# The middle tile of a 160-key attention window: 32 keys stacked four times in 128 rows, one full-height matmul per entry

## The chip, the cores and the metric

The kernel runs on one core of a Trainium2 chip. Its metric is the device time of one execution in microseconds. Matmuls run on TensorE (PE in the rows; PEld is its weight load, which fetches the stationary operand), element-wise work on VectorE (DVE), activations and plain copies on ScalarE (ACT), additions of the bias and the mask on GpSimd (POOL); SyncE (SP) issues the transfers.

## What is computed

A gated cross-attention layer and a gated feed-forward layer over two batches of 512 tokens, all in fp32. The change lies in the attention, of which this is the core:

```
q = (layernorm(x) @ Wq)          # 2 batches, 512 queries, 32 heads of 128
k = (ctx @ Wk);  v = (ctx @ Wv)  # 1024 keys
score = einsum('bqhd,bkhd->bhqk', q, k) / sqrt(128) + bias
score = where(mask, score, -inf)
probs = softmax(score)
ctx_out = einsum('bhqk,bkhd->bqhd', probs, v)
x = x + tanh(g_xattn) * (ctx_out @ Wo)
```

With these inputs the mask leaves, in each batch, keys that fit in a window of 160 of the 1024 (the kernel finds the window at run time and takes its "tight" branch). Only those 160 keys per batch are computed.

## The kernel before

**Two terms for every fp32 number.** Matmul operands are split into a high part, which is the number as TensorE's one-pass fp32r format holds it, and a low part, the rest. A product then takes three matmuls in one sum: high x high, high x low, low x high (`PASSES`, line 52). ScalarE makes each high part with a copy (`copy`, line 2653), VectorE each low part with a subtraction (`less`, line 1024).

**One head after another.** The 32 heads are written out in Python (`run_tight`), each engine has its own straight program for a head, and semaphores tie them. On TensorE a head `g` (`head`, line 2254) is, in this order: eight score tiles of 128 queries x 160 keys (`scores`), each followed by three of the 24 matmuls of V (`v_mms`); `fill(0)`, the 24 matmuls of the next head's K; `turn_v`, which transposes V; `turn_p` for tiles 0, 1 and 2, which transposes the probabilities; `fill(1)`, 24 matmuls of the next head's Q, 512 columns each; `pv` for tiles 0, 1 and 2, the product of probabilities and V; `fill(2)`, 24 more matmuls of the next head's Q. So all that ScalarE and VectorE do between the transposes and `pv` lies beside `fill(1)`. In the last head there is no next head, and the fills are transposes of the feed-forward weights (`turn_n`, line 2288, split by `take_n`); after it come three sweeps over all heads of the output projection, and the feed-forward part.

**Three tiles for 2 x 160 keys.** The 160 keys of a batch are 128 and 32. Tile 0 holds the 128 of batch 0, tile 2 the 128 of batch 1. Tile 1, the middle one, holds both batches' 32, each twice: rows 0 to 31 and 32 to 63 are batch 0, rows 64 to 95 and 96 to 127 are batch 1. In V the first copy of each is the high part and the second the low part (the two `less` of 32 rows at line 1412), so one matmul over 64 rows gives high x and low x at once. A batch's 64 rows write to that batch's own PSUM bank (`head_ps` for batch 0, `out_ps` for batch 1), so tile 1 takes one matmul of 64 rows per batch, once with the probabilities' high part and once with their low part: four in all (lines 2247 to 2251). Tiles 0 and 2 take three full ones each.

**Names.** `vT` is V as the projection leaves it, keys along the columns, with the 32 columns repeated; `V_TURNED` is the PSUM bank of its transpose, `v_n` the split V, `probs_mid` the repeated 32 columns of the probabilities, `P_BANKS` the PSUM banks of their transposes, `pT_n` their split form. A wait for `pT_lo` and `v_lo` stands ahead of `pv`.

Of the kernel before, what the change touches and what calls it, by code (L numbers as in the profile page):

```python
# [37 lines left out]
F32R = mybir.dt.float32r  # L38
# [4 lines left out]
P = 128  # L43
BANK = 512
KB = 1024
# [5 lines left out]
HI, LO = 0, 1  # L51
# [4 lines left out]
def program(nc, x, ctx_in, bias, mask, g_xattn, g_ffn, Wq, Wk, Wv, Wo, ffn_Wq, ffn_Wr, ffn_keys, ffn_values,  # L56
# [23 lines left out]
    KW = 160  # L80
# [7 lines left out]
    TT = TK // P  # L88
    GRAIN = 32
# [88 lines left out]
    v_n = at("v_n", part(VV, 0, 3), [P, 2, TT, DH], F32R)  # L178
    bias_n = at("bias_n", (VV[0] + 3 * KB, 6 * KB), [P, T, KW])
# [80 lines left out]
    with ExitStack() as stack:  # L260
# [43 lines left out]
        V_TURNED = score_half[0]  # L304
        N_TURN, N_QUERY, N_MISC = proj_ps, head_ps, out_ps
# [693 lines left out]
        def _(dve):  # L999
# [363 lines left out]
            def attend_tight():  # L1363
# [44 lines left out]
                def v_all(g):  # L1408
                    dve.wait_ge(v_hi, g + 1)
                    for b in range(B):  # L1410
                        low = slice((2 * b + 1) * TAIL, (2 * b + 2) * TAIL)
                        less(v_n[low, HI, 1, :], V_TURNED[low, P:2 * P], v_n[low, HI, 1, :])
                    turned_v = V_TURNED[:, 0:TK].rearrange("p (t d) -> p t d", d=DH)
                    less(v_n[:, LO, 0:TT:2, :], turned_v[:, 0:TT:2, :], v_n[:, HI, 0:TT:2, :]).then_inc(v_lo, 1)

                def pT_tile(g, n):
                    dve.wait_ge(pT_hi, TT * g + n + 1)
                    less(pT_n[:, n, LO, :], P_BANKS[n][:, :], pT_n[:, n, HI, :]).then_inc(pT_lo, 1)
# [407 lines left out]
        def _(pe):  # L1826
# [347 lines left out]
            def attend_tight():  # L2174
# [54 lines left out]
                def turn_v(g):  # L2229
                    pe.wait_ge(vT_sb, g + 1)  # L2230
                    pe.wait_ge(score_sb, T * g + T - 1)
                    turn_blocks(V_TURNED, [vT[:, k * P:(k + 1) * P] for k in range(TT)]).then_inc(v_turned, 1)
# [7 lines left out]
                def pv(g, n, first):  # L2240
# [6 lines left out]
                    passes = ((HI, HI), (HI, LO)) if n == 1 else PASSES  # L2247
                    for a, h in passes:
                        for b, rows in (((0, slice(0, P)),), ((0, slice(0, KS - P)), (1, slice(KS - P, P))), ((1, slice(0, P)),))[n]:
                            mm = pe.matmul(PV_BANKS[b][:, :], v_n[rows, a, n, :], pT_n[rows, n, h, :],  # L2250
                                           start=(n == b and (a, h) == passes[0]), stop=(n == b + 1 and (a, h) == passes[-1]))
# [392 lines left out]
        def _(act):  # L2644
# [259 lines left out]
            def attend_tight():  # L2904
# [28 lines left out]
                def vT_all(g):  # L2933
                    act.wait_ge(v_ps, g + 1)
                    act.wait_ge(v_turned, g)
                    copy(vT[:, P:2 * P].rearrange("p (b r k) -> p b r k", b=B, k=TAIL),
                         turn_ps[0][:, P:P + B * TAIL].rearrange("p (b k) -> p b k", k=TAIL).unsqueeze(2).to_broadcast((P, B, 2, TAIL)))
# [398 lines left out]
```

## Time and profile before

| | before |
|---|---|
| median of 3 runs | 1303.01 us |
| the runs | 1302.81, 1303.01, 1308.21 us |
| the profiled execution, its own time | 1308.22 us |
| its span from first to last instruction | 1306.4 us |
| TensorE busy | 1243.4 us, 95% of the span |
| VectorE, ScalarE, GpSimd busy | 732.5, 557.3, 190.5 us |
| mean granted TensorE clock | 0.981 of 2.4 GHz |

The 32 heads take the time from about 69 us to 853 us; the profiled execution is one of the longer ones. A busy share says how long an engine had an instruction in hand, and of TensorE, whose matmuls overlap, little else; the distance from the start of one matmul to the start of the next is what it costs.

### The profile page before, as it was taken

What the parts mean: (1) busy time and instruction counts of PE and PEld (TensorE: products, weight loads), DVE (VectorE), ACT (ScalarE), POOL (GpSimd) and SP (SyncE); (2) the same over time, 40 slices, a digit from 0 to 9 for tenths busy, and PEclk for the clock granted to TensorE, in tenths of its full rate; (3) what the DMA queues carried; (4) which work ended last, traced back from release to release, by engine and by line L of the source; (5) the groups of instructions that cost most, each with busy time, mean ns of one, the idle gap of its engine ahead of it and who ended that gap; (6) DMA issues with size and microseconds to landing.
All of it is one profiled execution on the core that took longest, in us unless ns stands there. A gap on an engine that the chain in (4) does not pass through costs nothing.

```text
span 1306.4 us, 19557 instructions
## 1 busy us (share of the span) xinstructions
PE 1243.4 (95%) x6751; PEld 1069.4 (82%) x6751; DVE 732.5 (56%) x1585; ACT 557.3 (43%) x1188; POOL 190.5 (15%) x283
## 2 busy tenths in 40 slices
PE   2799999999999999999999999899999999999985
PEld 2689889889889889889889889778888787788864
DVE  6656666666666666666665666532222574565466
ACT  2355444444454454454454454431111243453533
POOL 0112112112112112112112112000000051011032
PEclk9799999999999999999999999999999999999988
DMA  8244454454454454454454453765555566576713
GB/s 268 55 130 125 118 161 126 117 156 131 117 161 126 118 161 127 117 161 126 117 161 127 117 159 107 249 222 192 197 191 194 194 255 215 193 242 215 244 54 132
DMA packets 195759, 208.46 MB, mean 160 GB/s; under 512 B 14594, under 2 KB 146692, under 8 KB 195524
## 3 DMA queue, kind: packets, MB, share of 16 engines
q1 hardware_dynamic: 195652, 207.12, 50.5%
q8 instruction: 56, 0.92, 0.3%
q14 instruction: 51, 0.42, 0.1%
HBM read 169.33 MB, written 37.75 MB: 159 GB/s over the span
## 4 chain that ended last, share of the span: by engine, by line
PE 92%; DVE 4%; DMA 1%; issue 1%; ACT 1%; DVEq 0%; SPq 0%
PE proj_ps L2192 27%; PE turn_ps L2331 10%; PE score_ps L2331 9%; PE turn_ps L1843 9%; PE proj_ps L1843 9%; PE score_ps L1834 6%; PE proj_ps L2331 3%; PE head_ps L2250 3%; PE turn_ps L1829 3%; PE score_ps L1829 2%; PE out_ps L2250 2%; PE proj_ps L2373 2%; PE out_ps L2331 2%; PE head_ps L2331 2%; PE proj_ps L2309 1%; PE head_ps L2363 1%
## 5 line engine op out<-in xcount | busy, mean ns | idle before, releaser
L1027 DVE TENSOR_TENSOR wo_n<-wo_in,wo_n 128x1024 fp32r<-128x1024 f32 x96 | 126.9, 1323 | 220.2 <-ACT wo_n L2654 219.9
L941 POOL TENSOR_TENSOR bias_n<-bias_n,hide_n 128x160 f32<-128x160 f32 x256 | 139.7, 568 | 674.9 <-DMA bias_n<-in_fside_Bx32xSxS_dram 622.6
L2654 ACT ACTIVATE wo_n<-wo_in 128x1024 fp32r<-128x1024 f32 x96 | 101.8, 1060 | 256.0 <-PE out_ps L2331 139.6
L2192 PE MATMUL proj_ps<-xnT_p,wq 128*128 128x512 f32 x768 | 184.2, 396 | 1.4 <-DVE xnT_p L1027 1.4
L2192 PE MATMUL proj_ps<-xnT_p,wq_odd 128*128 128x512 f32 x768 | 181.4, 392 | 0.0
L2192 PEld LDWEIGHTS proj_ps<-xnT_p,wq 128*128 128x128 f32 x768 | 145.0, 191 | 32.0 <-DVE xnT_p L1027 1.8
L2192 PEld LDWEIGHTS proj_ps<-xnT_p,wq_odd 128*128 128x128 f32 x768 | 143.0, 188 | 29.6
L1843 PE MATMUL turn_ps<-ctxT_n,wv 128*128 128x320 f32 x768 | 163.6, 321 | 0.0
L1392 DVE CUSTOM_DVE_ANT_0 probs_n<-score_ps,bias_n 128x160 f32<-128x160 f32 x256 | 79.8, 321 | 127.4 <-PE score_ps L1834 67.8
L2930 ACT ACTIVATE probs_n<-probs_n,row 128x160 f32<-128x160 f32 x256 | 109.8, 429 | 93.2 <-DVE row L1392 93.2
L2331 PE MATMUL turn_ps<-wo_n,oT_in 128*128 128x512 f32 x576 | 149.1, 394 | 0.1
L2331 PE MATMUL score_ps<-wo_n,oT_in 128*128 128x512 f32 x576 | 146.3, 390 | 0.0
L2654 ACT ACTIVATE qT_p<-proj_ps 128x512 fp32r<-128x512 f32 x64 | 38.2, 597 | 221.6 <-PE proj_ps L2192 221.6
L2331 PEld LDWEIGHTS score_ps<-wo_n,oT_in 128*128 128x128 f32 x576 | 108.1, 188 | 22.9
L2331 PEld LDWEIGHTS turn_ps<-wo_n,oT_in 128*128 128x128 f32 x576 | 106.2, 188 | 23.0 <-issue 1.8
L1843 PE MATMUL proj_ps<-ctxT_n,wk 128*128 128x320 f32 x768 | 119.2, 311 | 1.4 <-DVE ctxT_n L1027 1.4
L1834 PE MATMUL score_ps<-kT_n,qT_p 128*128 128x160 f32 x768 | 117.9, 263 | 2.0 <-DVE row L1392 2.0
L1834 PEld LDWEIGHTS score_ps<-kT_n,qT_p 128*128 128x128 f32 x768 | 115.6, 189 | 4.7 <-issue 2.2
L1843 PEld LDWEIGHTS proj_ps<-ctxT_n,wk 128*128 128x128 f32 x768 | 115.1, 190 | 1.7 <-DVE ctxT_n L1027 1.7
L1843 PEld LDWEIGHTS turn_ps<-ctxT_n,wv 128*128 128x128 f32 x768 | 114.9, 191 | 0.0
L1028 DVE SCALAR_TENSOR_TENSOR qT_p<-proj_ps,qT_p 128x512 fp32r<-128x512 f32 x64 | 44.1, 689 | 85.9 <-ACT qT_p L2654 85.9
L962 POOL TENSOR_SCALAR hs_n<-hs_n,scal 128x1024 f32<-128x1024 f32 x8 | 23.2, 2905 | 413.9 <-PE proj_ps L2309 413.9
(233 smaller groups left out, 1588.1 us busy)
## 6 DMA issues: line engine op xcount, KB each, us to landing
wo_in<-in_L_xattn_Wo_dram SPq DMA_DIRECT2D x96, 512.0 KB, 4.3
oT_dram<-oT_n SPq DMA_DIRECT2D x64, 512.0 KB, 3.5
bias_n<-in_fside_Bx32xSxS_dram SPq DMA_DIRECT2D x256, 80.0 KB, 2.1
raw<-in_L_xattn_Wk_dram SPq DMA_DIRECT2D x32, 512.0 KB, 4.5
raw<-in_L_xattn_Wq_dram SPq DMA_DIRECT2D x32, 512.0 KB, 5.1
raw_v<-in_L_xattn_Wv_dram SPq DMA_DIRECT2D x32, 512.0 KB, 4.1
oT_in<-oT_dram SPq DMA_DIRECT2D x32, 512.0 KB, 4.0
oT_in<-oT_dram SPq DMA_DIRECT2D x64, 256.0 KB, 2.7
```

The lines of the kernel that those rows point to most:

```text
L941: nc.gpsimd.tensor_tensor(bias_n[:, n, :], bias_n[:, n, :], hide_n[:, n, :], ALU.add).then_inc(bias_masked, 1)
L1027: return V.tensor_tensor(dst, src, hi.bitcast(F32), ALU.subtract)
L1028: return V.scalar_tensor_tensor(out=dst, in0=src, scalar=scale, in1=hi.bitcast(F32), op0=ALU.mult, op1=ALU.subtract)
L1392: V.tensor_tensor_reduce(probs_tile(t), score_half[t % 2][:, 0:KW], bias_n[:, t, :], -1.0, NO_SCORE, ALU.add, ALU.min, negmax_p[:, t:t + 1 ...
L1829: last = pe.transpose(dst[:, n * P:n * P + rows], blk, ident[0:rows, 0:rows])
L1834: mm = pe.matmul(dst, a, b, start=(n == 0), stop=(n == len(pairs) - 1))
L1843: return pe.matmul(dst[:, 0:cols.stop - cols.start], w[m][:, a, c * DH:(c + 1) * DH], src[:, b, c, cols], start=(n == 0), stop=(n == 3 * N ...
L2192: return pe.matmul(dst[:, 0:cols.stop - cols.start], weights[:, a, c * DH:(c + 1) * DH], src[:, b, c, cols], start=(n == 0), stop=(n == 3 ...
L2250: mm = pe.matmul(PV_BANKS[b][:, :], v_n[rows, a, n, :], pT_n[rows, n, h, :], start=(n == b and (a, h) == passes[0]), stop=(n == b + 1 and ...
L2331: mm = pe.matmul(ACC_ALL[j][:, :], oT_in[:, k % 4, t // 2, a, t % 2 * P:(t % 2 + 1) * P], wo[k % 3][:, b, n * BANK:(n + 1) * BANK], start= ...
L2654: return A.activation(dst, src, ACT.Copy, scale=scale)
L2930: A.activation(probs_tile(t), probs_tile(t), ACT.Exp, bias=negmax_p[:, t:t + 1], scale=-1.0, accum_out=rowsum_p[:, t:t + 1]).then_inc(exp_ ...
```

## The change

In the middle tile each batch's 32 keys now stand four times in 128 rows, instead of twice in 64. V has four tiles instead of three (`VT_TILES`): 0 and 3 are the batches' 128 keys, 1 is batch 0's 32 keys four times, 2 is batch 1's. Of the four copies V holds high, low, high, low. The probabilities' tile 1 is transposed as before (batch 0's two copies in rows 0 to 63, batch 1's in rows 64 to 127), but is split so that batch 0's entry has the high part in its rows 0 to 63 and the low part in 64 to 127, and batch 1's entry the low part in 0 to 63 and the high part in 64 to 127. One matmul over 128 rows for each batch then gives all four products, low x low among them. `v_n` grows from 3 to 4 KB of a partition and `bias_n` moves up by 1 KB into room that was free.

```diff
@@ -86,6 +86,7 @@
     TC = B * KW
     TK = B * KS
     TT = TK // P
+    VT_TILES = 4
     GRAIN = 32
     NG = SK // GRAIN
     GC, KQ = 2 * KT, KH + 1
@@ -175,8 +176,8 @@
     ctxT_n = at("ctxT_n", part(C, 0, 24), [P, 2, NC, TC], F32R)
     hide_n = at("hide_n", part(HIDE, 4, 3), [P, T, KW], BF16)
     kT_n = at("kT_n", part(KQ_K, 0, 3), [P, 2, TC], F32R)
-    v_n = at("v_n", part(VV, 0, 3), [P, 2, TT, DH], F32R)
-    bias_n = at("bias_n", (VV[0] + 3 * KB, 6 * KB), [P, T, KW])
+    v_n = at("v_n", part(VV, 0, 4), [P, 2, VT_TILES, DH], F32R)
+    bias_n = at("bias_n", (VV[0] + 4 * KB, 5 * KB), [P, T, KW])
     probs_n = at("probs_n", part(BIAS, 1, 6), [P, QT, TC])
     probs_mid = at("probs_mid", part(C, 20, 4), [P, QT, B, 2, TAIL])
     raw_n = {"k": raw[:, 0, :], "q": raw[:, 1, :], "v": at("raw_v", part(HIDE, 0, 4), [P, D])[:, :]}
@@ -302,6 +303,7 @@
         ACC_ALL = ACC + [proj_ps[0], proj_ps[1], head_ps, out_ps]
         P_BANKS = [turn_ps[0], turn_ps[1], score_half[1]]
         V_TURNED = score_half[0]
+        MID_ROWS = (slice(0, P // 2), slice(P // 2, P))
         N_TURN, N_QUERY, N_MISC = proj_ps, head_ps, out_ps
         N_UNITS = proj_ps
         N_SLOTS = [[head_ps, head_ps], [head_ps, head_ps], score_half]
@@ -1407,15 +1409,19 @@
 
                 def v_all(g):
                     dve.wait_ge(v_hi, g + 1)
+                    turned_v = V_TURNED.rearrange("p (t d) -> p t d", d=DH)
                     for b in range(B):
                         low = slice((2 * b + 1) * TAIL, (2 * b + 2) * TAIL)
-                        less(v_n[low, HI, 1, :], V_TURNED[low, P:2 * P], v_n[low, HI, 1, :])
-                    turned_v = V_TURNED[:, 0:TK].rearrange("p (t d) -> p t d", d=DH)
-                    less(v_n[:, LO, 0:TT:2, :], turned_v[:, 0:TT:2, :], v_n[:, HI, 0:TT:2, :]).then_inc(v_lo, 1)
+                        less(v_n[low, HI, 1:3, :], turned_v[low, 1:3, :], v_n[low, HI, 1:3, :])
+                    less(v_n[:, LO, 0:VT_TILES:3, :], turned_v[:, 0:VT_TILES:3, :], v_n[:, HI, 0:VT_TILES:3, :]).then_inc(v_lo, 1)
 
                 def pT_tile(g, n):
                     dve.wait_ge(pT_hi, TT * g + n + 1)
-                    less(pT_n[:, n, LO, :], P_BANKS[n][:, :], pT_n[:, n, HI, :]).then_inc(pT_lo, 1)
+                    if n != 1:
+                        less(pT_n[:, n, LO, :], P_BANKS[n][:, :], pT_n[:, n, HI, :]).then_inc(pT_lo, 1)
+                        return
+                    less(pT_n[MID_ROWS[1], 1, 0, :], P_BANKS[1][MID_ROWS[0], :], pT_n[MID_ROWS[0], 1, 0, :])
+                    less(pT_n[MID_ROWS[0], 1, 1, :], P_BANKS[1][MID_ROWS[1], :], pT_n[MID_ROWS[1], 1, 1, :]).then_inc(pT_lo, 1)
 
                 def out_n(g, b):
                     dve.wait_ge(oT_hi, 2 * g + b + 1)
@@ -2229,7 +2235,7 @@
                 def turn_v(g):
                     pe.wait_ge(vT_sb, g + 1)
                     pe.wait_ge(score_sb, T * g + T - 1)
-                    turn_blocks(V_TURNED, [vT[:, k * P:(k + 1) * P] for k in range(TT)]).then_inc(v_turned, 1)
+                    turn_blocks(V_TURNED, [vT[:, k * P:(k + 1) * P] for k in range(VT_TILES)]).then_inc(v_turned, 1)
 
                 def turn_p(g, n):
 
@@ -2244,11 +2250,13 @@
                         pe.wait_ge(v_lo, g + 1)
                         if not first:
                             pe.wait_ge(oT_lo, 2 * g)
-                    passes = ((HI, HI), (HI, LO)) if n == 1 else PASSES
-                    for a, h in passes:
-                        for b, rows in (((0, slice(0, P)),), ((0, slice(0, KS - P)), (1, slice(KS - P, P))), ((1, slice(0, P)),))[n]:
-                            mm = pe.matmul(PV_BANKS[b][:, :], v_n[rows, a, n, :], pT_n[rows, n, h, :],
-                                           start=(n == b and (a, h) == passes[0]), stop=(n == b + 1 and (a, h) == passes[-1]))
+                    if n == 1:
+                        pe.matmul(PV_BANKS[0][:, :], v_n[:, HI, 1, :], pT_n[:, 1, 0, :], start=False, stop=True)
+                        mm = pe.matmul(PV_BANKS[1][:, :], v_n[:, HI, 2, :], pT_n[:, 1, 1, :], start=True, stop=False)
+                    else:
+                        for a, h in PASSES:
+                            mm = pe.matmul(PV_BANKS[n // 2][:, :], v_n[:, a, 3 * (n // 2), :], pT_n[:, n, h, :],
+                                           start=(n == 0 and (a, h) == PASSES[0]), stop=(n == 2 and (a, h) == PASSES[-1]))
                     mm.then_inc(pv_done, 1)
 
                 def head(g, first, last):
@@ -2933,20 +2941,24 @@
                 def vT_all(g):
                     act.wait_ge(v_ps, g + 1)
                     act.wait_ge(v_turned, g)
-                    copy(vT[:, P:2 * P].rearrange("p (b r k) -> p b r k", b=B, k=TAIL),
-                         turn_ps[0][:, P:P + B * TAIL].rearrange("p (b k) -> p b k", k=TAIL).unsqueeze(2).to_broadcast((P, B, 2, TAIL)))
-                    copy(vT[:, 0:2 * P * B].rearrange("p (b n) -> p b n", b=B)[:, :, 0:P],
+                    copy(vT[:, P:3 * P].rearrange("p (b r k) -> p b r k", b=B, k=TAIL),
+                         turn_ps[0][:, P:P + B * TAIL].rearrange("p (b k) -> p b k", k=TAIL).unsqueeze(2).to_broadcast((P, B, 4, TAIL)))
+                    copy(vT[:, :].rearrange("p (t n) -> p t n", n=P)[:, 0:VT_TILES:3, :],
                          turn_ps[0][:, 0:B * (KW + TAIL)].rearrange("p (b n) -> p b n", b=B)[:, :, 0:P]).then_inc(vT_sb, 1)
 
                 def v_all(g):
                     act.wait_ge(v_turned, g + 1)
                     act.wait_ge(pv_done, TT * g)
-                    copy(v_n[:, HI, :, :].rearrange("p t d -> p (t d)"), V_TURNED[:, 0:TK]).then_inc(v_hi, 1)
+                    copy(v_n[:, HI, :, :].rearrange("p t d -> p (t d)"), V_TURNED).then_inc(v_hi, 1)
 
                 def pT_tile(g, n):
                     act.wait_ge(p_turned, TT * g + n + 1)
                     act.wait_ge(pv_done, TT * g)
-                    copy(pT_n[:, n, HI, :], P_BANKS[n][:, :]).then_inc(pT_hi, 1)
+                    if n != 1:
+                        copy(pT_n[:, n, HI, :], P_BANKS[n][:, :]).then_inc(pT_hi, 1)
+                        return
+                    copy(pT_n[MID_ROWS[0], 1, 0, :], P_BANKS[1][MID_ROWS[0], :])
+                    copy(pT_n[MID_ROWS[1], 1, 1, :], P_BANKS[1][MID_ROWS[1], :]).then_inc(pT_hi, 1)
 
                 def weight_n(m, h):
                     if h < H:
```

On TensorE, from V's transposes to the end of the second Q fill, head 0 stands like this before (the place is the same in every head but the last):

```order
L1829 MATMUL score_ps<-ident,vT 128x128 x3
L1829 MATMUL turn_ps<-ident,probs_n 128x128 x4
L1829 MATMUL turn_ps<-ident,probs_mid 128x128 x4
L2192 MATMUL proj_ps<-xnT_p,wq_odd 128x512 x24
L2250 MATMUL head_ps<-pT_n,v_n 128x512 x4
L2250 MATMUL out_ps<-pT_n,v_n 128x512
L2250 MATMUL head_ps<-pT_n,v_n 128x512
L2250 MATMUL out_ps<-pT_n,v_n 128x512 x4
```

and like this after:

```order
L1835 MATMUL score_ps<-ident,vT 128x128 x4
L1835 MATMUL turn_ps<-ident,probs_n 128x128 x4
L1835 MATMUL turn_ps<-ident,probs_mid 128x128 x4
L2198 MATMUL proj_ps<-xnT_p,wq_odd 128x512 x24
L2258 MATMUL head_ps<-pT_n,v_n 128x512 x3
L2254 MATMUL head_ps<-pT_n,v_n 128x512
L2255 MATMUL out_ps<-pT_n,v_n 128x512
L2258 MATMUL out_ps<-pT_n,v_n 128x512 x3
```

V has one transpose more, and the ten matmuls of `pv`, four of them over 64 rows (the listing does not show their height), are eight, all over 128 rows and with no change of bank inside the middle tile but the one.

On VectorE the same stretch of head 0 before, from K's low part to the low part of the next V weights:

```order
L1027 TENSOR_TENSOR kT_n<-proj_ps,kT_n 128x320
L1027 TENSOR_TENSOR v_n<-score_ps,v_n 32x128 x2
L1027 TENSOR_TENSOR v_n<-score_ps,v_n 128x2x128
L1027 TENSOR_TENSOR pT_n<-turn_ps,pT_n 128x512 x2
L1027 TENSOR_TENSOR pT_n<-score_ps,pT_n 128x512
L1027 TENSOR_TENSOR wv<-raw_v,wv 128x1024
```

and after:

```order
L1029 TENSOR_TENSOR kT_n<-proj_ps,kT_n 128x320
L1029 TENSOR_TENSOR v_n<-score_ps,v_n 32x256 x2
L1029 TENSOR_TENSOR v_n<-score_ps,v_n 128x2x128
L1029 TENSOR_TENSOR pT_n<-turn_ps,pT_n 128x512
L1029 TENSOR_TENSOR pT_n<-turn_ps,pT_n 64x512 x2
L1029 TENSOR_TENSOR pT_n<-score_ps,pT_n 128x512
L1029 TENSOR_TENSOR wv<-raw_v,wv 128x1024
```

The two operations on 32 rows are twice as wide, and the middle tile's subtraction is two of 64 rows, each of which writes the other half of the rows than it reads. ScalarE's row changes in the same way: the copy of `vT`'s repeated columns goes from 128 to 256 columns, that of `v_n` from 384 to 512, and the middle tile's copy becomes two of 64 rows.

## Rows read from the trace of the kernel before

**Rows 1.** Page, part 2: granted TensorE clock in 40 slices, tenths.

```profile
PEclk9799999999999999999999999999999999999988
```

**Rows 2.** Busy time per engine, all heads; columns stretch, length, engines, clock, DMA, GB/s.

```profile
87.50:852.60 765.10, 760.19 (x4493) 671.94 (x4492) 464.87 (x1180) 377.05 (x937) 130.20 (x240) 1.00 0.48 139
```

**Rows 3.** TensorE's waits in the whole program, the one that lies in the heads.

```profile
PE score_ps L1834 <- DVE row L1392: 2.0, 1, 2.0
```

**Rows 4.** Timeline of TensorE, one head; start, duration of the merged group, line, tiles.

```profile
504.32 1.26 PE L2250 MATMUL head_ps<-pT_n,v_n 128*128 128x512 f32 x4
505.09 0.49 PE L2250 MATMUL out_ps<-pT_n,v_n 64*128 64x512 f32 x1
...
505.43 1.28 PE L2250 MATMUL out_ps<-pT_n,v_n 64*128 64x512 f32 x4
506.55 5.62 PE L2192 MATMUL proj_ps<-xnT_p,wq 128*128 128x512 f32 x24
512.01 0.46 PE L1834 MATMUL score_ps<-kT_n,qT_p 128*128 128x160 f32 x3
...
521.73 0.49 PE L1829 MATMUL score_ps<-ident,vT 128*128 128x128 f32 x3
522.05 0.60 PE L1829 MATMUL turn_ps<-ident,probs_n 128*128 128x128 f32 x4
...
528.83 1.26 PE L2250 MATMUL head_ps<-pT_n,v_n 128*128 128x512 f32 x4
```

**Rows 5.** The same timeline in windows of 0.2 us: inside `pv`, with weight loads.

```profile
504.77 0.81 PE L2250 MATMUL head_ps<-pT_n,v_n 128*128 128x512 f32 x2
505.09 0.18 PEld L2250 LDWEIGHTS head_ps<-pT_n,v_n 64*128 64x128 f32 x1 [0.35 <-issue]
...
505.75 0.19 PEld L2250 LDWEIGHTS out_ps<-pT_n,v_n 128*128 128x128 f32 x1 [0.36 <-issue]
...
506.09 0.62 PE L2250 MATMUL out_ps<-pT_n,v_n 128*128 128x512 f32 x2
```

**Rows 6.** Weight loads of line 2250: idle before them, us in all and times.

```profile
  issue: 23.1, 64
```

**Rows 7.** Groups of instructions by form: count, busy us, mean ns of one, idle before.

```profile
L1027 DVE TENSOR_TENSOR pT_n<-turn_ps,pT_n 128x512 fp32r<-128x512 f32 x64 | 41.0, 681 | 0.0
L1027 DVE TENSOR_TENSOR v_n<-score_ps,v_n 32x128 fp32r<-32x128 f32 x64 | 18.5, 290 | 1.4
L1027 DVE TENSOR_TENSOR v_n<-score_ps,v_n 128x256 fp32r<-128x256 f32 x32 | 13.6, 425 | 0.4
L2654 ACT ACTIVATE pT_n<-turn_ps 128x512 fp32r<-128x512 f32 x64 | 34.9, 595 | 0.6 <-PE turn_ps L1829 0.6
L2654 ACT ACTIVATE vT<-turn_ps 128x256 f32<-128x256 f32 x32 | 11.8, 369 | 0.0
L2654 ACT ACTIVATE vT<-turn_ps 128x128 f32<-128x128 f32 x32 | 8.2, 257 | 0.0
```

**Rows 8.** Timelines of VectorE and ScalarE in the head of rows 4.

```profile
522.92 1.03 DVE L1027 TENSOR_TENSOR v_n<-score_ps,v_n 32x128 fp32r<-32x128 f32 x3
...
525.06 0.68 DVE L1027 TENSOR_TENSOR pT_n<-score_ps,pT_n 128x512 fp32r<-128x512 f32 x1
...
529.66 0.69 DVE L1028 SCALAR_TENSOR_TENSOR qT_p<-proj_ps,qT_p 128x512 fp32r<-128x512 f32 x1 [2.79 <-ACT qT_p L2654]
...
519.85 0.53 ACT L2654 ACTIVATE vT<-turn_ps 128x128 f32<-128x128 f32 x2
```

**Rows 9.** The last head: timelines of VectorE and TensorE, then one stretch's clock.

```profile
847.50 0.68 DVE L1027 TENSOR_TENSOR wqT<-proj_ps,wqT 128x512 fp32r<-128x512 f32 x1
...
848.29 0.26 PE L2309 MATMUL proj_ps<-ident,wr_in 48*64 48x48 f32 x1 [2.55 <-issue]
...
850.10 1.95 PE L2250 MATMUL head_ps<-pT_n,v_n 128*128 128x512 f32 x4
...
850.00:851.00 1.00, 1.00 (x5) 0.90 (x4) 0.00 (x0) 0.74 (x2) 0.00 (x0) 0.50 0.00 0
```

## The prediction

> **What bounds the kernel now.** I read the busy table of the stretch with the heads first. There TensorE is busy 760 of 765 us at a granted clock of 1.00, that is 2.4 GHz, while VectorE has 465 us of work and ScalarE 377 [rows 2]; the clock is lower only near the start and the end of the program [rows 1]. A busy engine may still be held up by small waits, so the list of waits comes next: TensorE waits once in all the heads but the last, 2.0 us in the first one [rows 3]. The third view is the timeline of TensorE over one head. From one head's `pv` (504.32) to the next (528.83) it is 24.51 us, filled from end to end [rows 4]. So in 31 of 32 heads the time is the sum of what TensorE's own instructions take, start to start, and what VectorE, ScalarE and the transfers do counts only if it comes too late. The last head is different, and is treated by itself.
>
> Durations mislead here, since matmuls overlap. I price them by the distance of their starts. A full matmul of 512 columns in an unbroken row of them: 24 between 506.55 and 512.01, so 0.2275 us each [rows 4]. A transpose of 128 columns: three of V between 521.73 and 522.05, so 0.107 us each [rows 4].
>
> **What the middle tile costs now.** `pv` as a whole runs from 504.32 to 506.55, 2.23 us, for six full matmuls and four of 64 rows [rows 4]. The closer view shows how. Both batches' halves are in flight together: an `out_ps` half starts at 505.09, when `head_ps`'s weights of 64 rows load, and the next pair follows at 505.43 [rows 4, 5]. Four halves therefore take two places of 0.2275, not four. Six full ones and two places would be 8 x 0.2275 = 1.82 us. The other 0.41 us lies where the height changes. Going to 64 rows: the last full matmul starts at 504.77, and the next weight load not before 505.09, after 0.35 us without one. Going back to 128 rows: the weight load stands at 505.75, after 0.36 us without one, and the matmul after the first full one starts at 506.09, 0.34 us on instead of 0.23 [rows 5]. In an unbroken row each weight load is done while the matmul ahead still runs; at these two places it starts only when the array is empty, and lies open. Each change of height costs so half of 0.41, about 0.2 us. It happens twice a head in every head: 64 such pauses of weight loads, 23.1 us in all, 0.36 each [rows 6].
>
> Here the Trainium skill has two rules that pull in opposite ways, both in "TensorEngine Tiling (Array Packing)", section "Key Properties". One says that tiles of different rows load and multiply in parallel. By it alone the change has nothing to win: four halves side by side are worth two full ones, and the added transpose is a loss. The other says that a change of tiling mode, though not of tile, drains the engine. By both together the pauses of [rows 5] are the price, and the change takes them away. The trace agrees with both.
>
> **The change, part by part.**
>
> First, `pv`: eight full matmuls, none of another height than its neighbours. At 0.2275 each that is 1.82 us, a gain of 0.41 us per head. The bounds: if only one of the two changes' price goes, 0.2; if all, 0.41. I see nothing that could keep one, as the fills on both sides are of 128 rows, so I take 0.41.
>
> Second, `turn_v`: one transpose more, 0.107 us on TensorE's path in each head, with nothing to hide it.
>
> So a head is shorter by 0.41 - 0.107 = 0.303 us; in 31 heads 9.4 us.
>
> Third, VectorE. The two operations on 32 rows grow from 128 to 256 columns. The nearest rows are 290 ns for 32x128 and 425 ns for 128x256 [rows 7], so +0.135 each if the row count doesn't matter, 0.27 together. The subtraction of the middle tile becomes two of 64x512. No row shows that form. If half the rows took half the time it would cost nothing; if only columns count, one more of 681 ns [rows 7]. The 32-row group speaks for columns: 290 ns for a quarter of the rows. I take +0.68. In all +0.95 us, at most about 1.2 if each new piece also starts only when the one ahead has ended, as the three pieces of `v_n` do now (1.03 us for 0.290 + 0.290 + 0.425) [rows 7, 8].
>
> Fourth, ScalarE: `vT`'s repeated columns 257 to 369 ns, +0.11; `v_n` 128 columns more, +0.11 by the same rows; the middle tile's copy twice, +0.60 at most [rows 7]. In all +0.82 us.
>
> What covers them: the low part of the last probability tile ends at 525.74 and `pv` starts at 528.83 [rows 4, 8], a margin of 3.09 us against 0.95. Behind it on VectorE is queued the low part of the next V weights, 1.2 us, and then a wait of 2.79 us for ScalarE's copy of Q, which itself follows TensorE's 24 matmuls [rows 8]. The delay is used up there, ahead of the output's low part and of the next head's scores. On ScalarE the copies of `vT` end at 520.38, and `turn_v` starts at 521.73 [rows 4, 8]: 1.35 us of margin against 0.11. SyncE's next load of V weights waits for the low part mentioned and is issued a microsecond later, for use a head later. So in 31 heads parts three and four cost nothing. The cover is `fill(1)`; without it they would cost their full length.
>
> Fifth, the last head. There the fills are transposes, TensorE is not full, and part of the way runs at 1.2 GHz: 0.50 in the stretch after 850 [rows 9]. TensorE stands idle 2.55 us until 848.29, and what it waits for is VectorE's low part of `wqT`, which ends at 848.18 and is queued behind the very operations that grow [rows 9]. So their +0.95 us (1.3 at most, with a slower extra transpose ahead of them) comes through here. Against that `pv` at 850.10 gains its changes of height, 0.2 to 0.4 us. Net I take +0.7 us.
>
> Sum: -9.4 + 0.7 = -8.7 us. The profiled execution took 1308.2 us, so it would take 1299.5. The median of the three runs is 1303.0, as two of them are 5 us shorter than the profiled one. The heads' part should be the same in them, since it repeats to the last hundredth in the trace. The prediction is 1303.0 - 8.7 = **1294.3 us**, 0.67% less.
>
> **The rivals.**
>
> *The gap is not from the height.* The 0.41 us might belong to the middle tile as such, for instance to its change of banks at each matmul, and stay in part. For it: the trace has no row of full-height matmuls that follow this exact pattern. Against it: the next pair of halves changes banks too, and only the first load is late by more than a drain. If none of it goes, only the transposes remain: 32 x 0.107 + 0.95 = +4.4 us, 1307.4. This is also what the rule of independent tiles gives by itself. If half stays, 0.1 us net is won in 31 heads: about 1301.
>
> *VectorE comes last.* The two pieces that write across halves of the rows may be much slower than the 681 ns of a straight one. It decides once the added work passes the 3.09 us of margin: 0.27 + 2t - 0.68 > 3.09, so at t = 1.75 us per piece. At 2.1 us each it would be 3.8, TensorE would wait 0.7 us per head, and the heads would be longer by 0.4 instead of shorter by 0.3: +12.4 + 1, some 1316 us. Against it: a factor of three, of which no row shows a sign; the pieces of 32 rows cost what their columns say.
>
> *The clock.* In the last head a wait that is a microsecond longer can leave TensorE at 1.2 GHz into the first sweep. Each us at the low level costs half a us. That would take back 1 to 5 us: 1295 to 1299. The runs before also differ by 5 us among themselves; with two of three runs in the longer group the median would be 1299.5.
>
> *It goes better.* If the new work in the last head is hidden and its `pv` gains in full: -9.4 - 0.3, 1293.3; with a shorter stretch at the low clock 1292.
>
> **How the numbers follow.** The forecast, 1292 to 1296: 0.74. Clock or longer runs, 1296 to 1300: 0.12. Part of the gap stays, 1300 to 1303: 0.04. None of it goes, 1307: 0.05. VectorE last, or another hold-up in the heads, above 1310: 0.05. Leaving out the last three cases, 0.14, the range ends at 1299.5. Below it starts at 1291.0, a microsecond under the best case for what the runs differ by. A measurement of this kernel can tell about 0.5%, 6.5 us, from no change. Faster by more than that means under 1296.5: 0.76. Within it: the clock and the gap cases, 0.19. Slower, above 1309.5: 0.05.
>
> **What would show it.** In the profile of the changed kernel the distance from one head's `pv` to the next should be 24.20 us, against 24.51; `pv` itself 1.82 against 2.23; V's transposes 0.43 against 0.32; and the weight loads in `pv` should have no pauses of 0.35 us. VectorE's pieces of 64x512 should take about 0.68 us, and the low part of the last tile end some 2 us ahead of `pv`. In the last head the stop ahead of the `wr_in` transpose should be about a microsecond longer. If `pv` still takes over 2.1 us, the reading of the pauses was wrong; if a wait for VectorE stands ahead of `pv`, the margin was.

## The result and the profile after

| | before | changed |
|---|---|---|
| median of six runs each, on one chip | 1306.93 us | 1297.54 us |
| lowest and highest | 1302.81, 1308.21 | 1294.96, 1298.54 |
| ratio, 95% interval | | 0.9931 (0.9914 to 0.9949) |
| the profiled execution, its span | 1308.22, 1306.4 us | 1298.19, 1296.4 us |

The change makes the kernel 0.7% faster, 9 us. The forecast was 1294.3 us with a range of 1291.0 to 1299.5, worked out from a median of three runs (1303.01); six runs of the kernel before have theirs at 1306.93. So the measured 1297.54 lies in the range, but not in its main part of 1292 to 1296 (0.74): it is in the part named "clock or longer runs" (0.12), and longer runs are what the median of before turned out to be. The ratio forecast, 0.9933, is the fairer comparison, and the measured ratio agrees with it within its interval, which in time is 6.7 to 11.2 us less than before. Only runs in the fast state are compared here and below; one run in all was in the slow one, one of the four of `late_sixteen` (1404.5 us, mean granted clock 0.84).

The busy table of the heads, from the first head's `pv` to the start of the last one's, before and changed (stretch, length, then PE, PEld, DVE, ACT, POOL, the clock, DMA). The stretch of [rows 2] ends 2.5 us later, inside the last `pv`, so it is not the one to compare with.

```profile
87.70:850.10 762.40, 757.49 (x4484) 670.32 (x4482) 464.87 (x1180) 376.04 (x935) 130.20 (x240) 1.00 0.49 140
88.30:842.20 753.90, 747.75 (x4453) 678.57 (x4451) 501.96 (x1211) 404.98 (x966) 132.03 (x240) 1.00 0.49 141
```

TensorE is as full as before, the stretch is 8.5 us shorter, and VectorE has 37 us more to do in it, ScalarE 29. The timeline of TensorE in one head of the changed kernel, beside [rows 4]:

```profile
499.58 0.84 PE L2258 MATMUL head_ps<-pT_n,v_n 128*128 128x512 f32 x3
500.26 0.39 PE L2254 MATMUL head_ps<-pT_n,v_n 128*128 128x512 f32 x1
500.49 0.39 PE L2255 MATMUL out_ps<-pT_n,v_n 128*128 128x512 f32 x1
500.71 0.84 PE L2258 MATMUL out_ps<-pT_n,v_n 128*128 128x512 f32 x3
501.39 5.60 PE L2198 MATMUL proj_ps<-xnT_p,wq 128*128 128x512 f32 x24
...
516.54 0.60 PE L1835 MATMUL score_ps<-ident,vT 128*128 128x128 f32 x4
516.98 0.60 PE L1835 MATMUL turn_ps<-ident,probs_n 128*128 128x128 f32 x4
```

`pv` goes from 499.58 to 501.39, 1.81 us instead of 2.23, with 0.23 us from each matmul to the next all the way through. V's transposes take 0.44 us instead of 0.32. The pauses of the weight loads of [rows 6] are gone: by form, the loads of `pv` (count, busy us, mean ns, idle before them) are now

```profile
L2258 PEld LDWEIGHTS out_ps<-pT_n,v_n 128*128 128x128 f32 x96 | 18.4, 192 | 3.9
L2258 PEld LDWEIGHTS head_ps<-pT_n,v_n 128*128 128x128 f32 x96 | 18.3, 192 | 3.7
L2254 PEld LDWEIGHTS head_ps<-pT_n,v_n 128*128 128x128 f32 x32 | 6.1, 192 | 1.3
L2255 PEld LDWEIGHTS out_ps<-pT_n,v_n 128*128 128x128 f32 x32 | 6.1, 192 | 1.3
```

with 0.04 us idle before each on average, where before it was 0.36 us at each change of height. The prices of [rows 7] that had to be guessed, in the changed kernel:

```profile
L1029 DVE TENSOR_TENSOR pT_n<-turn_ps,pT_n 64x512 fp32r<-64x512 f32 x64 | 44.1, 689 | 1.8 <-ACT pT_n L2662 0.4
L2662 ACT ACTIVATE pT_n<-turn_ps 64x512 fp32r<-64x512 f32 x64 | 37.8, 590 | 0.6 <-PE turn_ps L1835 0.2
L1029 DVE TENSOR_TENSOR v_n<-score_ps,v_n 32x256 fp32r<-32x256 f32 x64 | 27.1, 424 | 3.8 <-ACT v_n L2662 0.2
```

Half the rows take all of the time of full height (689 ns against 681), and 32x256 takes 424 ns against 425 of 128x256, as forecast: in these forms only the columns count. The cover of [rows 8], on VectorE and on TensorE:

```profile
519.02 2.10 DVE L1029 TENSOR_TENSOR pT_n<-turn_ps,pT_n 128x512 fp32r<-128x512 f32 x3
521.16 0.69 DVE L1029 TENSOR_TENSOR pT_n<-score_ps,pT_n 128x512 fp32r<-128x512 f32 x1
...
523.77 0.84 PE L2258 MATMUL head_ps<-pT_n,v_n 128*128 128x512 f32 x3
```

The last low part is ready at 521.85, 1.92 us ahead of `pv`; before it was 3.09. And the last head, beside [rows 9]: VectorE, TensorE, then the clock of a stretch.

```profile
839.59 0.68 DVE L1029 TENSOR_TENSOR wqT<-proj_ps,wqT 128x512 fp32r<-128x512 f32 x1
...
840.37 0.26 PE L2317 MATMUL proj_ps<-ident,wr_in 48*64 48x48 f32 x1 [3.80 <-issue]
...
842.18 1.63 PE L2258 MATMUL head_ps<-pT_n,v_n 128*128 128x512 f32 x3
...
840.00:845.00 5.00, 4.63 (x16) 3.98 (x17) 0.27 (x1) 1.70 (x4) 0.00 (x0) 0.50 0.00 0
```

The stop ahead of `wr_in` is 3.80 us instead of 2.55, and what follows it up to 845 us goes at 1.2 GHz.

### The profile page after: what moved, and what is told of

Its sections match the earlier page's. It is cut to its first block, busy times and chain, and to the rows that moved or that the text cites. A ratio compares the mean times of both kernels' runs of the same rounds, so it can differ in the third digit from the quotient of the medians.

```text
span 1296.4 us, 19557 instructions
## 1 busy us (share of the span) xinstructions
PE 1234.6 (95%) x6719; PEld 1080.1 (83%) x6719; DVE 768.6 (59%) x1617; ACT 587.3 (45%) x1220; POOL 192.1 (15%) x283
## 4 chain that ended last, share of the span: by engine, by line
PE 92%; DVE 4%; ACT 1%; DMA 1%; issue 1%; DVEq 0%; SPq 0%; ACTq 0%
PE proj_ps L2198 27%; PE turn_ps L2339 10%; PE score_ps L2339 9%; PE turn_ps L1849 9%; PE proj_ps L1849 9%; PE score_ps L1840 6%; PE proj_ps L2339 3%; PE turn_ps L1835 3%; PE score_ps L1835 3%; PE proj_ps L2381 2%; PE head_ps L2258 2%; PE out_ps L2258 2%; PE out_ps L2339 2%; PE head_ps L2339 2%; PE proj_ps L2317 1%; PE head_ps L2371 1%
```

## The experiments

The table compares four numbers of each trace. The main ones are the distance, which is the mean of the 30 distances from the first matmul of one head's `pv` to that of the next (heads 0 to 30), and the last stretch, from the first matmul of head 30's `pv` to the first one of the output projection's sweeps. In the traces of before and of the changed kernel the distance repeats within a hundredth from head to head, far finer than the times, whose runs differ by 5 us and more. Each kernel has one trace, so its last stretch is one sample. Each ratio is to runs of the kernel before on the same chip; where a difference of a few tenths of a per cent is claimed below, it rests on the distance. The edits are shortened to the lines that matter.

| kernel | distance, us | `pv`, us | last stretch, us | stop ahead of `wr_in`, us | ratio to before |
|---|---|---|---|---|---|
| before | 24.507 | 2.232 | 34.20 | 2.55 | 1 |
| changed | 24.193 | 1.813 | 35.52 | 3.80 | 0.9931 |
| changed, again | 24.193 | 1.813 | 35.25 | 3.80 | 0.9940 (0.9921 to 0.9959) |
| `halves_again` | 24.634 | 2.232 | 36.11 | 3.80 | 1.0043 (1.0026 to 1.0060) |
| `banks_in_turn` | 24.193 | 1.814 | 35.62 | 3.80 | 0.9924 (0.9901 to 0.9948) |
| `one_transpose` | 24.633 | 2.232 | 35.53 | 2.61 | 1.0019 (0.9998 to 1.0041) |
| `more_pieces` | 24.507 | 2.233 | 36.17 | 3.52 | 1.0008 (0.9991 to 1.0025) |
| `four_changes` | 24.961 | 2.576 | 37.25 | 2.59 | 1.0126 (1.0097 to 1.0156) |
| `late_eight` | 24.194 | 1.814 | 35.78 | 4.18 | 0.9933 (0.9909 to 0.9957) |
| `late_sixteen` | 24.193 | 1.813 | 35.82 | 4.76 | 0.9928 (0.9900 to 0.9956) |
| `late_sixtyfour` | 25.427 | 3.029 | 40.02 | 8.12 | 1.0240 (1.0214 to 1.0267) |
| `wo_later` | 24.193 | 1.813 | 34.63 | 2.66 | 0.9948 (0.9930 to 0.9966) |
| `three_blocks` | 24.068 | 1.813 | 35.87 | 4.10 | 0.9906 (0.9887 to 0.9926) |
| `three_and_later` | 24.069 | 1.813 | 33.88 | 4.53 | 0.9883 (0.9862 to 0.9904) |

**Is it the height?** The theory: each change of height of the matmuls costs a place of its own. The rival: the gap belongs to the middle tile, its data or its banks. `halves_again` undoes the height, and with it goes from eight matmuls to ten; it leaves out the middle tile's products with the low part of the probabilities.

```diff
 if n == 1:
-    pe.matmul(PV_BANKS[0][:, :], v_n[:, HI, 1, :], pT_n[:, 1, 0, :], start=False, stop=True)
-    mm = pe.matmul(PV_BANKS[1][:, :], v_n[:, HI, 2, :], pT_n[:, 1, 1, :], start=True, stop=False)
+    for s in (0, 1):
+        pe.matmul(PV_BANKS[0][:, :], v_n[MID_ROWS[0], HI, 1, :], pT_n[MID_ROWS[0], 1, 0, :], start=False, stop=(s == 1))
+        mm = pe.matmul(PV_BANKS[1][:, :], v_n[MID_ROWS[1], HI, 2, :], pT_n[MID_ROWS[1], 1, 1, :], start=(s == 0), stop=False)
```

> The changed kernel, but its middle tile goes through TensorE as four matmuls of 64 rows again, two by two side by side; all else (four V transposes, the split in pieces of 64 rows) stays changed. It leaves out the product of the low parts of the middle tile's probabilities and takes the high one twice. If the gain comes from the changes of height, pv is 2.23 us again instead of 1.81, the distance from one head's pv to the next 24.61 us instead of 24.19, and the whole takes 32 x 0.42 = 13 us more than the changed kernel, about 1.003 of the kernel before (which has one transpose less). If the gap came from where the old layout put the middle tile's data, pv stays near 1.82 and the time near 0.993.

The distance is 24.634 us, 0.441 more than the changed kernel's, and `pv` is 2.232 again. Its timeline and the weight loads of its 64-row matmuls (idle before them, times):

```profile
531.11 0.84 PE L2260 MATMUL head_ps<-pT_n,v_n 128*128 128x512 f32 x3
531.88 0.49 PE L2255 MATMUL head_ps<-pT_n,v_n 64*128 64x512 f32 x1
531.88 0.49 PE L2256 MATMUL out_ps<-pT_n,v_n 64*128 64x512 f32 x1
532.22 0.39 PE L2255 MATMUL head_ps<-pT_n,v_n 64*128 64x512 f32 x1
532.22 0.39 PE L2256 MATMUL out_ps<-pT_n,v_n 64*128 64x512 f32 x1
532.54 0.96 PE L2260 MATMUL out_ps<-pT_n,v_n 128*128 128x512 f32 x3
...
  issue: 11.6, 32
```

The two halves of a pair start in the same hundredth, at 531.88 and at 532.22. Three full matmuls and two pairs are five places of 0.2275, 1.14 us, but the next full one stands at 532.54, 1.43 us after the first. The lateness does not sit at the two changes alone: from pair to pair, where the height stays, it is 0.34 us too, not 0.23. So this run does not tell yet whether the change or the pair costs. The data and the split are those of the changed kernel, so these had no part in the gain.

`banks_in_turn` asks the other half: eight full matmuls whose bank changes every time.

```diff
+for i, (a, h) in enumerate(PASSES):
+    for b in range(B):
+        mm = pe.matmul(PV_BANKS[b][:, :], v_n[:, a, 3 * b, :], pT_n[:, 2 * b, h, :], start=(i == 0), stop=False)
+mm.then_inc(pv_done, 1)
+for b in range(B):
+    pe.matmul(PV_BANKS[b][:, :], v_n[:, HI, 1 + b, :], pT_n[:, 1, b, :], start=False, stop=True).then_inc(pv_done, 1)
```

> The changed kernel with the eight full matmuls of pv in turn on the two PSUM banks, seven changes of bank instead of one. If height is all that costs, pv stays at 1.81 us and the distance at 24.19, ratio to the kernel before 0.993. If a change of bank from one matmul to the next costs the 0.1 us or so that the rival wanted (0.41 us over the four or five of the kernel before), pv grows by 0.5 to 0.7 us, the distance to 24.8 and the ratio to about 1.01. The output's copies start 0.7 us later; that is covered either way.

```profile
497.92 0.39 PE L2254 MATMUL head_ps<-pT_n,v_n 128*128 128x512 f32 x1
498.15 0.39 PE L2254 MATMUL out_ps<-pT_n,v_n 128*128 128x512 f32 x1
498.37 0.39 PE L2254 MATMUL head_ps<-pT_n,v_n 128*128 128x512 f32 x1
```

0.23 us from start to start over a change of bank, 24.193 us between heads: between full matmuls the bank costs nothing.

`four_changes` doubles the suspect in the kernel before, with the same ten matmuls in another order.

```diff
-for n in range(TT):
-    pv(g, n, first)
+mid(HI)
+end(0).then_inc(pv_done, 1)
+mid(LO).then_inc(pv_done, 1)
+end(1).then_inc(pv_done, 1)
```

Here and in `banks_in_turn` the waits of all three tiles also stand ahead of the first matmul; the margins, 3.09 us here and 1.92 there, cover that. `mid(h)` is the pair of 64-row matmuls with that part of the probabilities and `end(b)` the three full ones of tile 0 or 2.

> The kernel before with its ten matmuls of pv in another order: middle tile with the high probabilities (64 rows), tile 0 (128 rows), middle tile with the low ones (64), tile 2 (128). The height changes four times a head instead of twice, the number of matmuls is the same. If each change costs 0.21 us, pv grows from 2.23 to 2.65 us, the distance between heads from 24.51 to 24.93, and the whole by 13 us, ratio 1.010. If the middle tile costs its 0.42 us extra however it is placed, pv stays at 2.23.

The distance grows by 0.454 us for two changes more, 0.227 each; in `halves_again` two made 0.441, 0.22 each. The weight loads of the 64-row matmuls stop 64 times, 23.3 us, where `halves_again` has 32 stops and 11.6 us, and those of the full ones behind them stop another 64 times, 0.25 us each:

```profile
512.39 0.50 PE L2249 MATMUL head_ps<-pT_n,v_n 64*128 64x512 f32 x1
...
512.83 0.97 PE L2254 MATMUL head_ps<-pT_n,v_n 128*128 128x512 f32 x3
...
L2249 PEld LDWEIGHTS head_ps<-pT_n,v_n 64*128 64x128 f32 x64 | 11.9, 186 | 23.3 <-issue 23.3
L2254 PEld LDWEIGHTS out_ps<-pT_n,v_n 128*128 128x128 f32 x96 | 15.9, 192 | 9.7 <-issue 8.1
L2254 PEld LDWEIGHTS head_ps<-pT_n,v_n 128*128 128x128 f32 x96 | 15.8, 191 | 9.6 <-issue 8.0
```

Ten matmuls in two pairs and six full ones, as before, but twice the changes and twice the price: it goes with the number of changes, and is about one full matmul's place each. The late second pair is no price of its own. Here each pair stands alone, and the full matmul comes 0.44 us behind it (512.39 to 512.83), two steps' lateness in one. And as two changes of 0.227 already make the 0.441 of `halves_again` but for a hundredth, a pair costs one place. The Trainium skill's "TensorEngine Tiling (Array Packing)", section "Key Properties", says that a change of tiling mode drains TensorE and that different tiles can load and multiply in parallel. These traces agree with both: 0.22 us at each change, and a pair that starts at 531.88 together. The drain itself is not in the rows; what they show is the lateness and what it goes with.

**What does the transpose cost?** `one_transpose` is the kernel before with V's third block turned twice.

```diff
-turn_blocks(V_TURNED, [vT[:, k * P:(k + 1) * P] for k in range(TT)]).then_inc(v_turned, 1)
+turn_blocks(V_TURNED, [vT[:, k * P:(k + 1) * P] for k in (0, 1, 2, 2)]).then_inc(v_turned, 1)
```

> The kernel before with a fourth V transpose (the third block a second time, into columns of the bank that nothing reads): the cost side of the change on TensorE alone. It lies on the path, so each head grows by 0.107 to 0.109 us, from 24.507 to 24.616, and the whole by 3.5 us, ratio 1.0027. If something else filled the time (a wait that absorbs it) the distance stays at 24.507.

24.633 - 24.507 = 0.126 us, a little more than the 0.107 to 0.109 expected; 0.109 is seen at V itself, and the rest in the fill behind. With the height's price the two parts give the whole: -0.441 + 0.126 = -0.315 us, and the changed kernel has -0.314.

**Is the work of VectorE and ScalarE hidden?** `more_pieces` adds only that to the kernel before: the middle tile's copy and subtraction in two pieces of 64 rows, V's low part in two.

```diff
-less(pT_n[:, n, LO, :], P_BANKS[n][:, :], pT_n[:, n, HI, :]).then_inc(pT_lo, 1)
+for rows in (slice(0, 64), slice(64, P)):
+    ins = less(pT_n[rows, n, LO, :], P_BANKS[n][rows, :], pT_n[rows, n, HI, :])
+ins.then_inc(pT_lo, 1)
```

> The kernel before with only the added work of VectorE and ScalarE: the middle tile's copy and subtraction as two pieces of 64 rows each (straight, not across the halves), and V's low part as two pieces, +0.84 us on VectorE and +0.6 on ScalarE per head. If the cover of fill(1) holds, the distance between heads stays at 24.507 and only the last head grows, its stop ahead of the wr_in transpose from 2.55 to 3.3 us: +0.7 us in all, ratio 1.0005. If VectorE's work were on the path, +0.84 x 32 = 27 us, ratio 1.02.

The distance stays at 24.507 to the thousandth, and the stop in the last head goes to 3.52 us. So in 31 heads it is hidden, and in the last it makes 0.97 of the 1.25 us by which the stop grew.

How far the cover reaches was tried on the changed kernel, with the subtraction of the last probability tile in `pieces` of fewer columns: 8, 16 and 64.

```diff
+pieces = 64 if n == 2 else 1
+for c in range(pieces):
+    cols = slice(c * S // pieces, (c + 1) * S // pieces)
+    ins = less(pT_n[:, n, LO, cols], P_BANKS[n][:, cols], pT_n[:, n, HI, cols])
+ins.then_inc(pT_lo, 1)
```

> The changed kernel with the subtraction of the last probability tile in 8 pieces of 64 columns, by the same reckoning 0.22 us each, 1.8 us in place of 0.69, +1.1 us on VectorE ahead of pv. This is within the margin of 1.9 us, so the distance between heads stays at 24.19; only the last head grows, by a microsecond. If the margin is less than it looks, TensorE waits ahead of pv in every head.

> The changed kernel with the subtraction of the last probability tile cut into 16 pieces of 32 columns: by 290 ns for 128 columns and 681 for 512, a piece of 32 is about 0.19 us, so 3.1 us in place of 0.69, +2.4 us on VectorE ahead of pv, against the 1.9 us of margin that the trace of the changed kernel shows. If the cover ends where that margin says, TensorE waits 0.5 us ahead of the last part of pv in each head, the distance goes from 24.19 to 24.6 to 24.7, ratio to the kernel before about 1.005. If pieces of 32 columns take only 0.15 us or less, it stays hidden: distance 24.19.

Both stayed hidden. The second did not test what it was meant to, since my price of a piece was too high: 16 pieces took 1.66 us, not 3.1, as the 8 had taken 1.14, not 1.8. The 16 last 178 ns each, but they follow one another every 0.1 us.

```profile
518.65 1.66 DVE L1029 TENSOR_TENSOR pT_n<-score_ps,pT_n 128x32 fp32r<-128x32 f32 x16
```

So 64 pieces were needed.

> The changed kernel with the subtraction of the last probability tile in 64 pieces of 8 columns. The 16 pieces came one every 0.10 us, so 64 of them are about 6.3 us in place of 0.69, +5.6 us on VectorE. The margin for this tile is 1.9 us to the start of pv plus the 1.1 us of the five matmuls ahead of the one that waits, 3.05 us. If the cover is what the traces say, TensorE waits 2.5 to 2.7 us in each head ahead of the last three matmuls of pv, the distance goes from 24.19 to 26.8 and the ratio to the kernel before to about 1.055. If VectorE's lateness is absorbed elsewhere, the distance stays near 24.2.

```profile
518.05 4.76 DVE L1029 TENSOR_TENSOR pT_n<-score_ps,pT_n 128x8 fp32r<-128x8 f32 x64
...
520.66 0.84 PE L2262 MATMUL head_ps<-pT_n,v_n 128*128 128x512 f32 x3
521.34 0.39 PE L2258 MATMUL head_ps<-pT_n,v_n 128*128 128x512 f32 x1
521.57 0.39 PE L2259 MATMUL out_ps<-pT_n,v_n 128*128 128x512 f32 x1
522.86 0.97 PE L2262 MATMUL out_ps<-pT_n,v_n 128*128 128x512 f32 x3 [0.91 <-DVE pT_n L1029]
...
PE out_ps L2262 <- DVE pT_n L1029: 28.8, 31, 1.6
...
L1029 DVE TENSOR_TENSOR pT_n<-score_ps,pT_n 128x8 fp32r<-128x8 f32 x2048 | 152.3, 156 | 1.0
```

Pieces came every 0.074 us this time, so the added work is 4.76 - 0.69 = 4.07 us and not 5.6, and the wait is smaller than expected for that reason. But it is there, in 31 heads: the last three matmuls of `pv` start as soon as VectorE ends at 522.81, and the distance is 25.427, 1.23 longer. 4.07 - 1.23 = 2.84 us were covered, near the 1.92 + 1.13 = 3.05 (five matmuls' places) that the trace of the changed kernel offers this tile.

**The last head.** `wo_later` moves one step there: the split of the first block of Wo behind those of `wqT` and `keysT`.

```diff
 weight_n("v", g + 1)
-if last:
-    split_wo(0)
 fill(1)
+if last:
+    split_wo(0)
```

(VectorE; on ScalarE it goes behind the copy of `keysT`.)

> The changed kernel with one step of the last head later: the split of the first Wo block (1.2 us on VectorE, 1.05 on ScalarE) behind the splits of wqT, keysT instead of ahead of them. In the last head TensorE's stop ahead of the wr_in transpose should go from 3.80 to 2.6 us or less, and with it some of the way at 1.2 GHz; between heads nothing changes (24.19). If the stop is from VectorE's queue, 1.2 to 2 us less than the changed kernel. If it is from something else, the stop stays at 3.8.

```profile
838.46 0.68 DVE L1029 TENSOR_TENSOR wqT<-proj_ps,wqT 128x512 fp32r<-128x512 f32 x1
...
839.24 0.26 PE L2317 MATMUL proj_ps<-ident,wr_in 48*64 48x48 f32 x1 [2.66 <-issue]
```

The 1.14 us that the stop lost were VectorE's queue: it is 2.66 us now. The last stretch is 0.9 us shorter than in one trace of the changed kernel and 0.6 than in the other, and no time shows it: 0.9948 beside 0.9940 of the changed kernel, intervals of 0.002 to each side. The expected 1.2 to 2 us did not come. TensorE still goes through `pv` at 1.2 GHz, 3.56 us for it:

```profile
841.04:844.60 3.56, 3.56 (x10) 2.69 (x9) 0.41 (x1) 1.33 (x3) 0.00 (x0) 0.50 0.00 0
```

**A version that gives the transpose back.** Since the cover is there, `three_blocks` turns the middle block once, and ScalarE and VectorE write it to both halves. The transposes and the copy of `vT` go back to the lines of before; of the rest:

```diff
-copy(v_n[:, HI, :, :].rearrange("p t d -> p (t d)"), V_TURNED).then_inc(v_hi, 1)
+for b in range(B):
+    for rows in MID_ROWS:
+        copy(v_n[rows, HI, 1 + b, :], V_TURNED[MID_ROWS[b], P:2 * P])
+copy(v_n[:, HI, 0:VT_TILES:3, :], V_TURNED[:, 0:TK].rearrange("p (t d) -> p t d", d=DH)[:, 0:TT:2, :]).then_inc(v_hi, 1)
...
-    less(v_n[low, HI, 1:3, :], turned_v[low, 1:3, :], v_n[low, HI, 1:3, :])
+    less(v_n[lows[1 - b], HI, 1 + b, :], V_TURNED[lows[b], P:2 * P], v_n[lows[b], HI, 1 + b, :])
+for b in range(B):
+    less(v_n[lows[b], HI, 1 + b, :], V_TURNED[lows[b], P:2 * P], v_n[lows[b], HI, 1 + b, :])
```

> The changed kernel with only three V transposes, as before: the middle block is transposed once, with each batch's 32 keys twice, and ScalarE and VectorE write it to both halves of the rows. ScalarE has four copies of 64x128 more and VectorE four subtractions of 32x128 in place of two of 32x256, some +0.6 and +0.3 us per head. If the 1.9 us of margin covers that, a head loses the price of a transpose, 24.19 to 24.07, 4 us in all, ratio to the kernel before 0.990; the last head's stop grows by 0.3 to 0.6 us. If the margin doesn't cover it, the distance is 24.19 or more.

```profile
516.63 0.69 DVE L1029 TENSOR_TENSOR pT_n<-score_ps,pT_n 128x512 fp32r<-128x512 f32 x1
...
517.97 0.84 PE L2260 MATMUL head_ps<-pT_n,v_n 128*128 128x512 f32 x3
```

24.068 us between heads, 0.125 less, with 0.65 us of margin left at the start of `pv`. `changed_again` and `three_and_later`, which joins the two steps, ran on one chip:

> The changed kernel as it is, beside the two below on the same chip: distance between heads 24.193 us, ratio to the kernel before 0.993.

> Both steps at once: three V transposes, and the first Wo split later in the last head. If they add, distance 24.07 and a last head shorter by 1 to 2 us: 5 to 6 us less than the changed kernel, ratio to the kernel before 0.989.

1290.34 us against 1296.94 and, of the kernel before, 1305.83: ratio 0.9883 (0.9862 to 0.9904), the lowest of all, though its interval overlaps that of `three_blocks`. Of the 6.6 us to the changed kernel, 31 x 0.125 = 3.9 are the transposes; the last stretch is 1.4 us shorter in the traces, and the rest is within what runs differ by. The 1.4 us are not shown to be the later split's. The stop ahead of `wr_in` is not shorter here but longer, 4.53 us for the 4.10 of `three_blocks`: from V's transposes to the stop the granted clock was 1.00 (826.70 to 829.50 us), where the changed kernel has 0.65 (832.40 to 836.17), so TensorE reached the stop sooner.

## Why the prediction was right, and where its terms were off

**TensorE sets the time of a head, start to start.** Right: distance forecast 24.20, measured 24.193; -0.303 a head forecast, -0.314 measured, 9.7 us over 31 heads for 9.4.

**The gap lies at the changes of height.** Right, and shown by undoing it and by doubling it. The size was a little low: 0.41 us read inside `pv`, 0.441 in the distance, as 0.02 of it falls into the fill behind. The transpose is 0.126 for 0.107; there too 0.02 falls into the fill behind. One reading was looser than it says: the two pairs start 0.33 us apart, not 0.2275, and the two places came out right because the lateness of the second pair belongs to the price of the changes, as `four_changes` shows.

**VectorE and ScalarE are covered.** Right, but the term was the bound and not the value taken: VectorE's last low part came 1.17 us closer to `pv` (3.09 to 1.92), and its work grew by 37 us over 31 heads, 1.2 each, for 0.95 as taken and 1.2 as the bound. The bound's reason holds: the middle tile's two pieces start only when the piece ahead has ended. One full piece and two that cross the halves take 2.10 us; with two straight ones, in `more_pieces`, it is 1.98:

```profile
499.83 1.98 DVE L1027 TENSOR_TENSOR pT_n<-turn_ps,pT_n 128x512 fp32r<-128x512 f32 x3
```

The Trainium skill, "VectorE: DVE Perf Modes", section "Two Vector instructions with no wait between them", says that an instruction whose output starts in another group of 32 partitions than the last one's is held until all earlier ones have finished. The trace agrees: the first piece that crosses starts 0.71 us after the full one, the first straight one 0.60, and the totals differ by the 0.12 us.

**The last head.** This is the step that missed in size: +0.7 us net was taken, and it was +1.8 in the traces. The last stretch grew by 1.32 us although it holds head 30's `pv`, which is 0.44 shorter, so the last head itself grew by 1.76. The stop grew by 1.25 us instead of 0.95, of which 0.97 is in `more_pieces` too; it is 3.80 us in both traces of the changed kernel. And the gain of 0.2 to 0.4 us that I gave its `pv` does not show: `pv` took 2.92 us before and 3.35 after. Its stretch in before, in the changed kernel and in `one_transpose`, then the stop ahead of it in `one_transpose`:

```profile
850.10:853.02 2.92, 2.92 (x13) 1.73 (x11) 0.07 (x1) 1.32 (x3) 0.00 (x0) 0.79 0.00 0
...
842.18:845.53 3.35, 3.35 (x11) 2.59 (x10) 0.21 (x1) 1.32 (x3) 0.00 (x0) 0.54 0.00 0
...
854.38:858.54 4.16, 4.16 (x13) 2.37 (x12) 0.69 (x1) 1.33 (x3) 0.00 (x0) 0.50 0.00 0
...
852.58 0.26 PE L2309 MATMUL proj_ps<-ident,wr_in 48*64 48x48 f32 x1 [2.61 <-issue]
```

The changed `pv` stands nearly all at 1.2 GHz (granted 0.54), the one before only in part (0.79). That the longer stop made this is not shown, and two runs speak against it: `one_transpose` has the `pv` of before and a stop of 2.61 us, and its `pv` goes at 0.50 and takes 4.16 us; `wo_later` has a stop of 2.66 us and 0.50 as well. In `one_transpose` the last stretch is 1.33 us longer than before, 1.23 of it in this `pv`. With all of `pv` at 1.2 GHz the eight matmuls (3.56 us in `wo_later`) do beat the ten (4.16), so the gain is there at like clock. How much of the +1.76 belongs to the change beyond the longer stop stays open. The rival of the clock did not come as told either: it had 1.2 GHz last into the first sweep, and in the changed kernel the granted clock is 1.00 from the end of `pv` to the sweep (845.53 to 849.61 us).

**The sum.** The parts that the change touches give -9.7 + 1.8 = -8.0 us in the traces (rounded at the end), for -8.7 forecast. The two profiled executions differ by 10.0. Of that, 2.5 us lie behind the start of the sweeps (449.3 against 446.8 us), where the kernels are alike. Over the fourteen traces that stretch lies between 446.0 and 449.3 us, and the first `pv` between 84.7 and 88.4. The two traces of the changed kernel differ by 2.7 us, 2.6 of it ahead of the first `pv`. Such differences say nothing of the change. The measured 9.4 us and the 8.0 of the traces lie to either side of the 8.7, and the interval, over 2 us to each side, cannot tell them apart. That the total came out within a microsecond although the last head missed by 1.1 is partly luck.

**The rivals that fell.** Banks and layout: `banks_in_turn`, `halves_again`. VectorE as the bound: a piece of 64 rows costs 689 ns, not 1.75 us; past the margin, as in `late_sixtyfour`, TensorE does wait in 31 heads.

## What to carry to other kernels

Where TensorE is full, read the distance from start to start, and look for weight loads that stop at a place where only the height of the matmuls changes: here two halves side by side cost one place, but going to them and back cost about one place each way. To fill the other rows with a second copy of the data, and take a product that nobody asked for, was cheaper (0.126 us for the transpose against 0.441). Work moved to engines with a measured margin costs nothing until the margin is used up, except at an end where the cover is missing; price that end by itself, and from more than one trace, as its clock differs between traces of like kernels.

## What I had not expected of the hardware

A change of height costs 0.22 us, within a hundredth of the place of a full matmul of 512 columns (0.23 us), whether it is two or four a head. Small VectorE pieces are cheaper than their durations say: 64 of them of 8 columns last 156 ns each in the rows, and come every 74 ns. And the same ten matmuls of the last head's `pv`, behind stops of 2.55 and 2.61 us, took 2.92 us in one trace and 4.16 in another, at granted clocks of 0.79 and 0.50.
